# GpSimd's moments in eight operations for nine, and inverse norms by one Newton step and one of third order for three Newton steps

**Profiler page.** One profiled execution on the slowest core, in us unless ns is written; L12 is line 12 of the kernel. 1 busy time (PEld: TensorE's weight loads), 2 busy tenths in 40 slices (PEclk: granted clock), 3 DMA queues, 4 the chain that ended last, 5 costly groups with the idle time before them and its releaser, 6 DMA issues.

```text
span 3083.0 us, 63330 instructions
## 1 busy us (share of the span) xinstructions
PE 2921.4 (95%) x20790; PEld 2025.7 (66%) x20790; DVE 2716.7 (88%) x5906; ACT 2181.7 (71%) x4510; POOL 1879.6 (61%) x4658
## 2 busy tenths in 40 slices
PE   3999999999999999999999999999999999999984
PEld 2677777557777765677776667777755777776552
DVE  3788888889999989899998989999989999998975
ACT  1677767887777779677676977776788777777941
POOL 1577766437777753777776357777744777775342
PEclk9999999999999999999999999999999999999987
DMA  1011111002222210222221012222100222221024
GB/s 50 17 40 33 33 33 33 9 17 64 64 64 65 72 39 1 67 72 69 64 64 48 1 48 64 64 64 64 56 25 17 64 64 67 72 68 33 5 83 133
DMA packets 30939, 154.80 MB, mean 50 GB/s; under 512 B 6483, under 2 KB 6676, under 8 KB 30612
## 3 DMA queue, kind: packets, MB, share of 16 engines
q1 hardware_dynamic: 30612, 150.74, 17.5%
HBM read 76.06 MB, written 74.66 MB: 49 GB/s over the span
## 4 chain that ended last, share of the span: by engine, by line
POOL 44%; PE 32%; issue 17%; DVE 3%; ACT 2%; DMA 0%; POOLq 0%; SPq 0%; DVEq 0%
PE ps L1016 9%; PE ps L1065 8%; PE ps L941 5%; POOL eq L434 5%; POOL mo_x L387 5%; POOL mo_t L387 4%; POOL nxy L416 3%; POOL ninv L421 3%; POOL mo_x L380 3%; POOL ny L414 3%; POOL nxy L418 2%; POOL cinv L428 2%; PE ps L905 2%; POOL mo_t L372 1%; POOL n2c L402 1%
## 5 line engine op out<-in xcount | busy, mean ns | idle before, releaser
L941 PE MATMUL ps<-wfT,xn 97*112 97x384 f32 x1792 | 729.9, 515 | 3.4 <-DVE cosb L691 2.8
L1016 PE MATMUL ps<-tok,w1T 98*128 98x392 f16 x2880 | 615.1, 337 | 1.6 <-ACT turns L564 1.6
L505 ACT ACTIVATE sq<-ps 112x384 f32<-112x384 f32 x896 | 432.4, 490 | 212.9 <-PE ps L941 209.8
L757 DVE TENSOR_REDUCE hmax<-ps 128x1 f32<-128x392 f32 x720 | 393.7, 561 | 61.0 <-PE ps L1016 49.1
L1016 PEld LDWEIGHTS ps<-tok,w1T 98*128 98x128 f16 x2880 | 284.6, 99 | 203.9 <-issue 48.6
L941 PEld LDWEIGHTS ps<-wfT,xn 97*112 97x112 f32 x1792 | 275.9, 181 | 191.6 <-issue 54.4
L681 DVE TENSOR_REDUCE n<-sq 112x32 f32<-112x1536 f32 (+1 forms) x256 | 394.3, 1540 | 7.1 <-ACT sq L505 3.9
L561 ACT ACTIVATE turns<-ps,scale 128x1176 f32<-128x1176 f32 x240 | 367.9, 1533 | 43.0 <-DVE scale L777 38.7
L448 POOL CAST turns<-turns 128x392 f16<-128x392 f32 x240 | 169.3, 706 | 353.5 <-ACT turns L561 352.0
L472 ACT ACTIVATE xnT<-ps,mo_x 112x96 f32<-112x96 f32 x896 | 304.1, 447 | 68.8 <-POOL mo_x L389 68.8
L832 DVE SCALAR_TENSOR_TENSOR turns<-turns 128x1176 f16<-128x1176 f32 x240 | 333.5, 1390 | 0.0
(11 more groups left out here) (136 smaller groups left out, 6339.5 us busy)
## 6 DMA issues: line engine op xcount, KB each, us to landing
xbuf<-in_x SPq DMA_DIRECT2D x64, 588.0 KB, 4.7
out<-xbuf SPq DMA_DIRECT2D x64, 588.0 KB, 6.0
turns<-out SPq DMA_DIRECT2D x60, 588.0 KB, 6.3
out<-turns SPq DMA_DIRECT2D x60, 588.0 KB, 4.4
cst<-in_constants SPq DMA_DIRECT2D x1, 644.0 KB
tok<-in_L_ffn_W SPq DMA_DIRECT2D x2, 142.5 KB
wf<-in_L_conv_Wf SPq DMA_DIRECT2D x1, 144.0 KB
tok<-in_L_conv_Wv SPq DMA_DIRECT2D x1, 144.0 KB
```

What stands on the lines that cost most here:

```text
L505: nc.scalar.activation(sq[:, t, :], bank(2 + t % 2, TN, D), ACT.Square).then_inc(f_sq, 1)
L757: v.tensor_reduce(o, bank(6 + u % 2, 128, HT), AX.X, ALU.max, apply_absolute_value=True)\
L941: mm(bank(2 + t % 2, TN, D), xn[:, k % 2, t * TN:(t + 1) * TN], wfT[:, :], start=True, stop=True)\
L1016: ins = mm(dst, w1T[:, c * 128:(c + 1) * 128], tok[:, bass.ds(place, 1), part, s * HT:(s + 1) * HT].rearrange("p a n -> p (a n)"), start=p ...
```

**Starting point.**

| what | value |
|---|---|
| time, median of 3 (range) | 3082.18 us (3080.43 to 3089.51) |
| the profiled execution's own time / its span | 3084.92 us / 3083.0 us |
| busy: PE, PEld, DVE, ACT, POOL | 95%, 66%, 88%, 71%, 61% |
| chain that ended last, shares | POOL 44%, PE 32%, issue 17%, DVE 3%, ACT 2% |
| a quarter in the first group, in the chain from L949 (398.07) to the next (416.39) | 18.32 us |
| one operation of the Newton steps: L414, L416, L418, L421 | 278, 303, 238, 302 ns, each x384 |
| short operations of the moments: L373, L374 (x) | 205, 203 ns |
| L380, scale and eps of the variance: x, t | 735 ns, 217 ns |
| ScalarE's L472 (xnT) waiting for GpSimd's L389 | 68.8 us, 104 times |

**Task.**

```python
def _ln_c(v, eps=1e-06):                # over the channels; _ln_t is the same with eps=1e-05
    m, s = mean(v, axis=1), var(v, axis=1)
    return (v - m) / sqrt(s + eps)
# attention, per head (8 heads of 48) and quarter image (784 pixels, 16 centers)
cen_n = cen / maximum(norm(cen, axis=-1), 1e-12)
tok_n = tok / maximum(norm(tok, axis=-1), 1e-12)
sim = sigmoid(beta + alpha * einsum('bmc,bnc->bmn', cen_n, tok_n))
sim = sim * one_hot(argmax(sim, axis=1))          # each pixel keeps its best center
agg = (einsum('bmn,bnc->bmc', sim, v2) + vc) / (sim.sum(-1) + 1)
out = einsum('bmn,bmc->bnc', sim, agg)
x = x + project(out)
# feed-forward, sign weights; activations are scaled by the largest of a group of 6 images
x = x + quantise(gelu(quantise(ln_t(x) @ W1s + b1)) @ W2s + b2)
```

**Change tried.** In `moments` the sums of the means and of the second moments are written by one operation on two rows, where two were; the scaling of the variance stands ahead of the halving, and the waits follow. In the inverse norms the first Newton step is as before, and the second and third give way to one step of third order, y(1.875 - 1.25 s + 0.375 s^2) with s = x y^2, in six operations. The cosine waits for that step.

```diff
-                    nc.gpsimd.tensor_tensor(w[:, 0, :], a[:, :, 1], a[:, :, 4], ALU.add).then_inc(S[s + "_sum"], 1)
+                    nc.gpsimd.tensor_tensor(w[:, 0:4:2, :], means(a, 1), means(a, 4), ALU.add).then_inc(S[s + "_sum"], 1)
                     nc.gpsimd.tensor_tensor(w[:, 1, :], a[:, :, 1], a[:, :, 4], ALU.subtract).then_inc(S[s + "_dif"], 1)
-                    nc.gpsimd.tensor_tensor(w[:, 2, :], a[:, :, 2], a[:, :, 5], ALU.add).then_inc(S[s + "_m2"], 1)
                     done(pool, s + "_sum", q)
+                    nc.gpsimd.tensor_scalar(w[:, 6, :], w[:, 2, :], 1.0 / C, eps, ALU.mult, ALU.add).then_inc(S[s + "_v"], 1)
                     done(pool, s + "_dif", q)
                     nc.gpsimd.tensor_scalar(w[:, 3:5, :], w[:, 0:2, :], -0.5, 0.0, ALU.mult, ALU.add)\
                         .then_inc(S[s + "_half"], 1)
-                    done(pool, s + "_m2", q)
-                    nc.gpsimd.tensor_scalar(w[:, 6, :], w[:, 2, :], 1.0 / C, eps, ALU.mult, ALU.add).then_inc(S[s + "_v"], 1)
                     done(pool, s + "_half", q)
                     nc.gpsimd.tensor_tensor(w[:, 5, :], w[:, 4, :], w[:, 4, :], ALU.mult).then_inc(S[s + "_d2"], 1)
+                    done(pool, s + "_v", q)
                     done(pool, s + "_d2", q)
-                    done(pool, s + "_v", q)
...
+            def means(a, at):
+                return a[:, :, at:at + 2].rearrange("p t j -> p j t")
...
+            def cubic(k, q, place, use):
+                done(pool, "n_newton1", q)
+                nc.gpsimd.tensor_tensor(ny2[:, :], ninv[:, :], ninv[:, :], ALU.mult).then_inc(S["n_square1"], 1)
+                done(pool, "n_square1", q)
+                nc.gpsimd.tensor_tensor(nxy[:, :], ny2[:, :], n2c[:, :], ALU.mult).then_inc(S["n_part1"], 1)
+                done(pool, "n_part1", q)
+                nc.gpsimd.tensor_scalar(ny2[:, :], nxy[:, :], 0.375, -1.25, ALU.mult, ALU.add).then_inc(S["n_slope1"], 1)
+                done(pool, "n_slope1", q)
+                nc.gpsimd.tensor_tensor(nxy[:, :], ny2[:, :], nxy[:, :], ALU.mult).then_inc(S["n_curve1"], 1)
+                done(pool, "n_curve1", q)
+                nc.gpsimd.tensor_scalar(nxy[:, :], nxy[:, :], 1.0, 1.875, ALU.mult, ALU.add).then_inc(S["n_factor1"], 1)
+                done(pool, "n_factor1", q)
+                nc.gpsimd.tensor_tensor(ninv[:, :], ninv[:, :], nxy[:, :], ALU.mult).then_inc(S["n_inverse"], 1)
...
-            attention = [(X, 1, moments("x", EPS_C)), (M, 1, norm_guess), (M, 1, newton(0)), (M, 1, newton(1)),
-                         (M, 1, newton(2)), (X, 1, center_squares), (X, 1, center_norms), (A, 0, marks),
+            attention = [(X, 1, moments("x", EPS_C)), (M, 1, norm_guess), (M, 1, newton), (M, 1, cubic),
+                         (X, 1, center_squares), (X, 1, center_norms), (A, 0, marks),
...
-                done(dve, "n_newton3", q)
+                done(dve, "n_inverse", q)
```

More of the change, by code:

```diff
@@ L174, in build @@
         b1s, b1l = early(C + 2, F), early(C + 2, F)
-        NAMES = """x_side x_T x_stats x_sum x_dif x_m2 x_half x_d2 x_v x_var x_rstd x_shift x_norm0 x_norm xn_ps0 xn_ps xn_copied0 xn_copied cen_x cen_f cen_bd
+        NAMES = """x_side x_T x_stats x_sum x_dif x_half x_d2 x_v x_var x_rstd x_shift x_norm0 x_norm xn_ps0 xn_ps xn_copied0 xn_copied cen_x cen_f cen_bd
             cen_sq q_ps cen_n2 cen_inv q_scaled q_T q_done s_ps n2_done n2_floor n_newton0 n_square0 n_part0 n_factor0 n_newton1
-            n_square1 n_part1 n_factor1 n_newton2 n_square2 n_part2 n_factor2 n_newton3 cos_done sig_done top_done eq_done
+            n_square1 n_part1 n_slope1 n_curve1 n_factor1 n_inverse cos_done sig_done top_done eq_done
             eqT_ps eqT_copied first_ps sim_done simT_ps0 simT_ps simT_copied0 simT_copied u_ps u_done a_ps a_rden a_mul a_half a_done o_ps0 o_ps t_done
-            t_T t_stats t_sum t_dif t_m2 t_half t_d2 t_v t_var t_rstd t_shift t_norm0 t_norm n_ps0 n_ps n_hi0 n_hi n_lo0 n_lo c_min final""".split()
+            t_T t_stats t_sum t_dif t_half t_d2 t_v t_var t_rstd t_shift t_norm0 t_norm n_ps0 n_ps n_hi0 n_hi n_lo0 n_lo c_min final""".split()
         S = {n: sem("s_" + n) for n in NAMES}
@@ L407, in norm_guess, with newton @@
                                         ALU.mult, ALU.add).then_inc(S["n_newton0"], 1)
[L409 to L422, removed]
+            def newton(k, q, place, use):
+                done(pool, "n_newton0", q)
+                nc.gpsimd.tensor_tensor(ny2[:, :], ninv[:, :], ninv[:, :], ALU.mult).then_inc(S["n_square0"], 1)
+                done(pool, "n_square0", q)
+                nc.gpsimd.tensor_tensor(nxy[:, :], ny2[:, :], n2c[:, :], ALU.mult).then_inc(S["n_part0"], 1)
+                done(pool, "n_part0", q)
+                nc.gpsimd.tensor_scalar(nxy[:, :], nxy[:, :], -0.5, 1.5, ALU.mult, ALU.add).then_inc(S["n_factor0"], 1)
+                done(pool, "n_factor0", q)
+                nc.gpsimd.tensor_tensor(ninv[:, :], ninv[:, :], nxy[:, :], ALU.mult).then_inc(S["n_newton1"], 1)
```

**Outcome.** The edit hardly moved the run time (-0.4%).

| | before | after |
|---|---|---|
| time, median of 10 | 3084.03 us | 3072.89 us (3061.22 to 3076.8) |
| ratio, 95% interval | | 0.996 (0.9946 to 0.9974) |
| the profiled execution's own time / its span | 3084.92 / 3083.0 us | 3076.73 / 3074.8 us |
| a quarter in a middle group, marks to marks | 18.73 us | 18.67 us |
| a quarter in the first group | 18.32 us | 18.34 to 18.35 us |

The account below looks back on a forecast made before the run. GpSimd's chain was taken to bound middle-group quarters at 18.72 us, with TensorE's 18.32 us as the floor. The cosine starting some 0.3 us earlier, times 96 quarters, gave 29 us: 3053 us, range 3036 to 3080.

Parts of the forecast that it names:

- One short operation of each of the two moments, 0.2 us or a little more: GpSimd's x and t moments: removing one short operation from each saves 0.2 us or a little more per quarter.
- Only the [x] moments move it: VectorE's row at 914.72, ahead of the cosine, hangs on the x moments through ScalarE's normalisation and TensorE's L905.
- The Newton saving alone is worth about 0.1 us: GpSimd's inverse norms: removing two of twelve operations, about 0.73 us, gains only about 0.1 us a quarter by itself.
- A later operation of the x moments would meet VectorE's hold, and one of 0.28 us fall away behind it: GpSimd's x moments: a later operation meets VectorE's hold, about 0.28 us falls away, the cosine starts some 0.3 us earlier.
- TensorE's wait for the cosine, 33.7 us, would shrink and give 0.3 us a quarter: TensorE waits for the cosine 96 times, 0.35 us each; this shrinks as the cosine starts some 0.3 us earlier.
- TensorE as the bound of 18.32 us: First group's steady loop: TensorE bounds a quarter at 18.32 us, and bounds middle groups once GpSimd gives back 0.40 us.

**Why the prediction was wrong.**

The direction was right and the size was not: 3053 us was forecast with at least 3036 and at most 3080, 3072.89 was measured, a gain of 11 us instead of 29. The direction was right by luck: the half of the change that was to bring the gain costs time, and the other half brings more than was forecast. The main cause is the new order of operations in the t moments, GpSimd's layer-norm statistics for the feed-forward tokens. They stand on the loop that sets the time of a quarter in the middle groups, and from their first operation to the reciprocal root they take 2.04 us where they took 1.91. With the third-order step alone the kernel took 3058.23 us, ratio 0.9912; with the new moments alone 3090.65 us, ratio 1.0015; with both 3072.89, ratio 0.996.

- **"One short operation of each of the two moments, 0.2 us or a little more"** was to leave the moments. This step failed first. The forecast priced the removed operation at its duration. It stood in a gap: the halving that follows it waits for the difference to end, 0.37 us after its start, and the removed sum filled that time. With the old order and eight operations, the t moments took 1.93 us up to the reciprocal root, against 1.91 with nine. The order that the change chose puts the square right behind the halving it waits for, and makes it 2.04. A term of -0.2 us or more was really +0.13 for t; with only the order put back, the quarter fell from 18.67 to 18.56 us.
- **"Only the [x] moments move it"** named the wrong loop: VectorE's row ahead of the cosine was said to hang on the x moments, the statistics for the attention. In a middle group the loop runs from GpSimd's marks of the best center to the t moments, to ScalarE's normalised tokens, TensorE's transposes and products, VectorE's row and the cosine (scores times inverse norms), VectorE's list up to the maxima, and the marks again. With the t moments alone put back to nine operations, the quarter fell from 18.67 to 18.56 us and the kernel to 3061.51 us.
- **"The Newton saving alone is worth about 0.1 us"** was half of it: 0.19 us, 18.73 to 18.54, with the third-order step alone. The forecast let the cosine, which started at 915.12, start no earlier than the end of VectorE's preceding row at 914.99. But freed, the cosine starts 0.18 us after the start of that row and overlaps its end; held, it started 0.40 after.
- **A later operation of the x moments would meet VectorE's hold, and one of 0.28 us fall away behind it**: the whole sum, 0.3 us times 96, rested on this. The hold was read rightly (before, the scaling took 0.87 us and ended with VectorE's instruction), its use was not. The halving met it and took 0.92 us, and the square and the sum of the variance still stood behind it, as before. The last operation of the x moments starts 9.38 us after the marks where it was 9.29: 0.09 later, not 0.3 earlier.
- **TensorE's wait for the cosine, 33.7 us, would shrink and give 0.3 us a quarter**: it shrank to 1.6 us and gave nothing of that size. It was a wait of the weight loads, behind which TensorE had other work: the features' matmuls started at 916.37 before, within the matmuls ahead of them, whose end is modelled at 916.53. After the change they start later after the marks, 16.14 us against 16.01.
- **TensorE as the bound of 18.32 us** was not put to the test: the best middle groups reached 18.54. In the first group the quarter takes 18.34 to 18.35 us in the two kernels whose t moments have the new order and 18.31 to 18.33 in the four others, so there too the t moments are not wholly free.
- **Only the steady quarters were summed.** The two profiled executions differ by 8.2 us, and the quarters are 5.9 of them: 88 steady quarters of the middle groups took 1649.1 us before and 1643.2 after. The way to the last marks ahead of the first second pass gave 0.7. The stretches from the last marks ahead of a second pass through it and the first full slot behind it, four in all, took 4.7 us more, 615.3 against 610.6; such a slot takes about 19 us or about 23, and more of them were long in the execution after. From the last marks ahead of the fifth group's second pass to the end, 6.4 us were gained, 283.8 to 277.5; that stretch took 274.8 to 280.5 us in the three other kernels with the third-order step and 281.6 with the moments alone. The forecast left it out, and how its gain splits was not taken apart.

**What to carry to other kernels.**

An operation that stands in a gap, while the next one waits for an older result, may cost nothing: the sum removed here saved nothing. Price a removal by the distance from start to start of its neighbours, not by its duration, and ask what the next operation will wait for instead. When independent operations are reordered in a chain of short dependent ones, keep them between producer and consumer, so that as few operations as possible wait for the one right ahead. And a change in two parts is to be judged in two parts: here one paid for the other.

**What the runs showed of the hardware.**

- In the middle groups one GpSimd operation of the x moments takes about 0.9 us where it takes 0.22 in the first group. Its end follows that of the VectorE operation that finishes an output and has two inputs in SBUF: 907.46 and 907.38 in the kernel before. In one slot of the last pass, with three such VectorE operations in a row (2.73 us), one GpSimd operation took 2.80 us; in another such slot three GpSimd operations in a row took 1.02, 0.80 and 0.80. The Trainium skill, "SBUF — State Buffer", section "Who interferes with whom", says that a VectorE instruction with two SBUF inputs contends with a GpSimd instruction that reads SBUF, over ports that are an exclusive lock; the trace agrees.
- The first full slot of a middle group's first pass takes about 19 us or about 23, in the kernel before (19.03 in two groups, 23.05 and 23.17 in the others) and after (18.75 in one, 23.10 to 23.12 in three), and not in the same groups; with the third-order step alone two such slots took 20.44 and 21.88. Single executions differ by some us for this alone; what decides it was not looked into.
